# A two-layer local-attention block: masks, sums of squares and gate spread as own steps, with new step orders on every engine

**Trace summary.** The page is one execution under the profiler, slowest core; times in us unless marked ns, Lnnn a source line. Parts: engine busy times, 40 slices in busy tenths (PEclk is TensorE's granted clock), DMA queues, the critical chain, the costliest instruction groups (busy, mean ns, idle before and its releaser), DMA issues.

```text
span 826.8 us, 20278 instructions
## 1 busy us (share of the span) xinstructions
PE 739.7 (89%) x7391; PEld 544.2 (66%) x7391; DVE 642.8 (78%) x1575; ACT 651.9 (79%) x1543; POOL 560.0 (68%) x428
## 2 busy tenths in 40 slices
PE   5698799988999998898989999999989999998885
PEld 4576566665776766666667776666667767666753
DVE  4859886877897977778889887687889966867742
ACT  3166858889998976989897887888898988788863
POOL 2277791978987861786997872487899871877801
PEclk9999999999999999999999999999999999999996
DMA  7000000000000000000000100000000000000000
GB/s 246 2 14 15 1 2 1 1 2 2 1 2 27 2 1 27 2 2 2 2 1 2 27 1 27 2 2 2 1 2 2 15 1 15 1 2 2 2 14 13
DMA packets 12713, 10.05 MB, mean 12 GB/s; under 512 B 1088, under 2 KB 11720, under 8 KB 12616
## 3 DMA queue, kind: packets, MB, share of 16 engines
q1 hardware_dynamic: 12616, 8.77, 3.5%
HBM read 6.67 MB, written 2.10 MB: 11 GB/s over the span
## 4 chain that ended last, share of the span: by engine, by line
PE 37%; ACT 19%; POOL 19%; issue 12%; DVE 12%; DMA 1%; POOLq 0%; SPq 0%; ACTq 0%; DVEq 0%
ACT probs L1148 7%; PE pair L842 6%; POOL qk L1713 6%; POOL roots L1658 5%; PE dense L997 4%; PE mixed L888 4%; POOL qk L1704 3%; ACT probs_t L1156 3%; PE pair L928 2%; PE dense L988 2%; PE dense L985 2%; PE dense L1079 2%; PE dense L986 2%; PE dense L1082 2%; PE mixed L953 1%
## 5 line engine op out<-in xcount | busy, mean ns | idle before, releaser
L1658 POOL TENSOR_TENSOR roots<-powers,minus_half 128x16 f32<-128x16 f32 (+1 forms) x65 | 191.9, 2952 | 5.3
L1713 POOL TENSOR_TENSOR qk<-qk,turned_s 128x512 f32<-128x512 f32 x128 | 168.1, 1330 | 7.4 <-DVE turned_s L1592 5.4
L1148 ACT ACTIVATE probs<-pair,neg_max 128x128 f32<-128x128 f32 x512 | 139.2, 410 | 9.2 <-DVE neg_max L1409 8.5
L1592 DVE TENSOR_TENSOR turned_s<-dense,tables 128x512 f32<-128x512 f32 x128 | 87.5, 683 | 24.5 <-ACT qk L1273 22.9
L1079 PE MATMUL dense<-wq_hi,h_hi 128*128 128x512 f32 x192 | 90.3, 470 | 15.0 <-DVE turned_s L1592 7.6
L1704 POOL TENSOR_TENSOR qk<-qk,tables 128x512 f32<-128x512 f32 x64 | 83.1, 1302 | 29.4 <-ACT qk L1273 29.3
L1409 DVE TENSOR_REDUCE neg_max<-pair 128x4 f32<-128x512 f32 x128 | 81.1, 683 | 22.6 <-PE pair L928 22.3
L1269 ACT ACTIVATE squares<-dense 128x512 f32<-128x512 f32 x128 | 78.5, 615 | 19.0 <-PE dense L1082 13.7
L842 PE MATMUL pair<-eye_s,probs 128*128 128x128 f32 x512 | 76.0, 279 | 14.3 <-ACT probs L1148 13.9
L1597 DVE TENSOR_REDUCE powers<-squares 128x8 f32<-128x512 f32 x128 | 86.5, 676 | 0.0
L1391 DVE TENSOR_TENSOR qk<-qk,roots 128x1024 f32<-128x1024 f32 x64 | 82.3, 1287 | 1.0 <-POOL roots L1658 1.0
(11 more groups left out here) (210 smaller groups left out, 1782.1 us busy)
## 6 DMA issues: line engine op xcount, KB each, us to landing
x_in<-n_L_attn_embeddings_dram SPq DMA_DIRECT2D x8, 256.0 KB, 3.0
out_dram<-hn SPq DMA_DIRECT2D x8, 256.0 KB, 2.2
qk<-in_L_ffn_wqkv_dram SPq DMA_DIRECT2D x1, 1536.0 KB, 8.6
qk<-in_L_ffn_w_dram SPq DMA_DIRECT2D x1, 682.0 KB, 10.4
wo_s<-in_L_ffn_wo_dram SPq DMA_DIRECT2D x2, 256.0 KB
o_t<-in_L_wmod_dram SPq DMA_DIRECT2D x1, 384.0 KB, 4.3
band_s<-const_band_dram SPq DMA_DIRECT2D x1, 256.0 KB, 5.5
probs<-const_rotary_dram SPq DMA_DIRECT2D x1, 256.0 KB, 9.6
```

The source lines that it names most:

```text
L1148: last = act.activation(probs[:, ring, hh, :], banks[m][:, hh * P:(hh + 1) * P], ACT.Exp, bias=neg_max[:, ring, hh:hh + 1], scale=1.0)
L1592: dve.tensor_tensor(turned_s[:, t % 2, m, :].rearrange("p (h a b) -> p h a b", h=HEADS, a=2), halves[:, :, ::-1, :], rot(layer, t, 2 * m + 1),
L1658: return pool.tensor_tensor(to, of, minus_half[0:of.shape[0], 0:of.shape[-1]], ALU.pow)
L1713: pool.tensor_tensor(part, part, turned_s[:, t % 2, m, :], ALU.add).then_inc(added, 1)
```

**Timings so far.**

| what | value |
|---|---|
| median of 3 runs | 829.01 us |
| profiled execution, its own time | 828.6 us |
| span of its trace | 826.8 us |
| PE busy | 739.7 us, 89% |
| ACT busy | 651.9 us, 79% |
| DVE busy | 642.8 us, 78% |
| POOL busy | 560.0 us, 68% |
| chain that ended last | PE 37%, ACT 19%, POOL 19%, issue 12%, DVE 12% |

**Task.**

```python
# conditioning: six rows per sequence from silu(c) @ wmod: sa, ca, ga, sb, cb, gb
h = layernorm(x) * (1 + ca) + sa
diffs = h[:, 1:] - h[:, :-1]                       # steps between tokens
sims = cos(diffs, guides); g = softmax(2 * sims)   # 64 guide rows
blend = 0.6 * diffs / |diffs| + 0.4 * g @ guides
x = x + gate(ga) * weighted_mean_over_8_steps(blend, tanh(2 |diffs|))
y = layernorm(x) * (1 + cb) + sb
for layer in range(2):
    q, k, v = split(shift_token(y) @ wqkv)         # 8 heads of 64
    q, k = rotary_xpos(l2norm(q), l2norm(k))
    y = y + softmax(mask(8 * q @ k.T)) @ v @ wo    # windows of 64, own and the one before
    a, g = split(layernorm(shift_token(y)) @ w1 + b1)
    y = y + (a * gelu(g)) @ w2 + b2
out = x + gate(gb) * y
# gate(g) = sign(g) * max(|g|, 0.25)
```

**Change tried.** Six things are changed, and every list of ORDER and BANK_OF_USE are written anew.

1. The wide copy of the gates (a copy of 128x2048) leaves the step "wide" and becomes the step "spread", behind new.sims; the second gate's four small operations become "last", behind setup.dots.
2. The four copies of the turned gates from PSUM go from VectorE to ScalarE, behind new.mix; VectorE waits for them in the first new.gate.
3. ScalarE touches Exp right behind the first Silu. GpSimd's tables wait for the first new.sims.
4. The low weights are awaited where they are first used: two parts for the first unit's projections, the third for slot 3's and for the first ff.up.
5. The mask matmuls of attention, which opened the step "score", are steps of their own for each half, and the sum of squares of a projection tile, which closed the step "tile" on VectorE, is the step "norm".
6. At the tail, four steps "hold", each ten transposes into a bank that is free by then, stand between ff.stats, ff.norm and ff.up of the last unit. At the head, "warm" steps move by a place.

In the new lists the steps that both kernels have move by one to two places on average (518 of PE's 957 are at another place). The diff, without most of the lists:

```diff
@@ ORDER, pe, head @@
-        -1/3:new.stream -1/3:setup.warm.3 0/2:new.turn 0/2:proj.tile.0.0 0/2:proj.tile.0.1 0/2:proj.tile.0.2
+        -1/3:new.stream 0/2:new.turn -1/3:setup.warm.3 0/2:proj.tile.0.0 0/2:proj.tile.0.1 0/2:proj.tile.0.2
...
@@ ORDER, pe, tail @@
+        4/2:ff.down.0 4/2:ff.down.1 4/2:ff.down.2 4/2:a.project 4/2:store.turn 4/3:ff.stats 4/3:setup.hold.2
+        4/3:setup.hold.3 4/3:ff.norm 4/3:setup.hold.4 4/3:setup.hold.5 4/3:ff.up.1.0 4/3:ff.up.0.0 4/3:ff.up.1.1
...
@@ -869,6 +912,10 @@
 
                     for _ in range(WARM_TURNS):
                         pe.transpose(mixed[:, 0:P], eye_s[:, :], eye_s[:, :])
+                elif what == "hold":
+
+                    for _ in range(WARM_TURNS // 2):
+                        pe.transpose(pair[1][0][:, 0:P], eye_s[:, :], eye_s[:, :])
                 elif what == "gate":
                     pe.wait_ge(gates_wide, 1)
                     pe.wait_ge(dots_set, 1)
@@ -902,18 +949,21 @@
                     if m == 1 and past(2 * tau - 2):
                         pe.wait_ge(mix_normed, 2 * tau - 2)
                     turn_four(banks[m], lambda k: qk[s][:, t, m * INNER + k * P:m * INNER + (k + 1) * P]).then_inc(turned[m], 1)
+                elif what == "mask":
+
+                    m = step[3]
+                    pe.wait_ge(kept[m], tau + 1)
+                    if tau == 0:
+                        pe.wait_ge(masks_set, 1)
+                    rows = slice(DH * m, DH * (m + 1))
+                    for w in range(2):
+                        pe.matmul(banks[m][w * WIN:(w + 1) * WIN, :], eye_h[rows, rows],
+                                  mask_h[rows, t % 2, w, :].rearrange("p (o n) -> p o n", o=1).broadcast_to([WIN, 4, P]),
+                                  start=True, stop=False, skip_group_check=True)
                 elif what == "score":
 
                     pe.wait_ge(kept[0], tau + 1)
                     pe.wait_ge(kept[1], tau + 1)
-                    if tau == 0:
-                        pe.wait_ge(masks_set, 1)
-                    for m in range(2):
-                        rows = slice(DH * m, DH * (m + 1))
-                        for w in range(2):
-                            pe.matmul(banks[m][w * WIN:(w + 1) * WIN, :], eye_h[rows, rows],
-                                      mask_h[rows, t % 2, w, :].rearrange("p (o n) -> p o n", o=1).broadcast_to([WIN, 4, P]),
-                                      start=True, stop=False, skip_group_check=True)
                     for hh in range(4):
                         for w in range(2):
                             for m in range(2):
@@ -978,6 +1028,8 @@
                     at, n = HID_CHUNKS[step[2]]
                     base = (HID, 0)[step[3]]
                     pe.wait_ge(ff_hi, before + 1)
+                    if before == 0:
+                        pe.wait_ge(weights_ready, DEPTH + 1)
                     if refilled(i, slot, step):
                         pe.wait_ge(*read_before(i, slot, step))
                     to = bank(i, slot, step)[0:n, :]
@@ -1068,8 +1120,11 @@
                     return
                 t, m = step[2:]
                 pe.wait_ge(qkv_hi, before + 1)
+                if t == 0 and i == 0 and slot == 2:
+                    pe.wait_ge(weights_ready, DEPTH)
+                if t == 0 and i == 0 and slot == 3:
+                    pe.wait_ge(weights_ready, DEPTH + 1)
                 if t == 0 and m == 0 and i == 0 and slot == 2:
-                    pe.wait_ge(weights_ready, 3)
                     pe.wait_ge(wo_in, 16 * 3 * DEPTH)
                 rows = slice(t * P, (t + 1) * P)
                 if refilled(i, slot, step):
@@ -1110,10 +1165,18 @@
                 if step[1] == "silu":
                     act.wait_ge(row_in, 16)
                     act.activation(crow, crow, ACT.Silu).then_inc(silu_done, 1)
+                    act.wait_ge(halves_set, 1)
+                    act.activation(spare_a[:, 1:2], three_halves[:, 0:1], ACT.Exp)
                 elif step[1] == "hi":
                     layer = step[2]
                     act.wait_ge(w_in, 32)
                     act.activation(wq_hi[:, layer, :], stage_q[:, layer, :], ACT.Copy).then_inc(weights_hi, 1)
+                elif step[1] == "gate":
+                    act.wait_ge(gates_turned, 1)
+                    for k in range(4):
+                        last = act.activation(gate_a[:, 4 * k:4 * k + 4, :].rearrange("p s d -> p (s d)"),
+                                              pair[k // 2][k % 2][:, :], ACT.Copy)
+                    last.then_inc(gates_set, 1)
 
             def attention(i, slot, step):
                 s, layer, before = att(i, slot)
@@ -1352,24 +1415,18 @@
                     for row in (MOD_CA, MOD_CB):
                         last = dve.tensor_scalar(mod[:, row, :], mod[:, row, :], 1.0, None, ALU.add)
                     last.then_inc(mod_set, 1)
-                elif what == "wide":
-
-                    own = Chain(gate_self, 0)
+                elif what in ("wide", "last"):
+
+                    own = Chain(gate_self, 0 if what == "wide" else 4)
                     dve.wait_ge(mod_self, 1)
-                    for row in (MOD_GA, MOD_GB):
-                        gate = mod[:, row, :]
-                        own.done(dve.tensor_scalar(sign, gate, 0.0, 2.0, ALU.is_ge, ALU.mult))
-                        own.done(dve.scalar_tensor_tensor(gate, gate, -1.0, gate, ALU.mult, ALU.max))
-                        own.done(dve.tensor_scalar(gate, gate, 0.25, None, ALU.max))
-                        own.done(dve.scalar_tensor_tensor(gate, sign, -1.0, gate, ALU.add, ALU.mult))
+                    gate = mod[:, MOD_GA if what == "wide" else MOD_GB, :]
+                    own.done(dve.tensor_scalar(sign, gate, 0.0, 2.0, ALU.is_ge, ALU.mult))
+                    own.done(dve.scalar_tensor_tensor(gate, gate, -1.0, gate, ALU.mult, ALU.max))
+                    own.done(dve.tensor_scalar(gate, gate, 0.25, None, ALU.max))
+                    own.done(dve.scalar_tensor_tensor(gate, sign, -1.0, gate, ALU.add, ALU.mult))
+                elif what == "spread":
                     dve.tensor_copy(gate_wide, mod[:, MOD_GA, :].rearrange("p (s o) -> p s o", o=1)
                                     .broadcast_to([P, n_seq, P])).then_inc(gates_wide, 1)
-                elif what == "gate":
-                    dve.wait_ge(gates_turned, 1)
-                    for k in range(4):
-                        last = dve.tensor_copy(gate_a[:, 4 * k:4 * k + 4, :].rearrange("p s d -> p (s d)"),
-                                               pair[k // 2][k % 2][:, :])
-                    last.then_inc(gates_set, 1)
                 elif what == "lo":
                     layer = step[2]
                     dve.wait_ge(weights_hi, layer + 1)
@@ -1534,6 +1591,8 @@
                 elif what == "gate":
 
                     own = Chain(z.stepped, base + 10)
+                    if unit == 0:
+                        dve.wait_ge(gates_set, 1)
                     for k in range(2):
                         dve.wait_ge(*filled_at(i, slot, (NEW, "sum"), k))
                         src = bank(i, slot, (NEW, "sum"), k)
@@ -1592,6 +1651,10 @@
                     dve.tensor_tensor(turned_s[:, t % 2, m, :].rearrange("p (h a b) -> p h a b", h=HEADS, a=2),
                                       halves[:, :, ::-1, :], rot(layer, t, 2 * m + 1),
                                       ALU.mult).then_inc(empty(i, slot, step), 1)
+                elif what == "norm":
+                    t, m = step[2:]
+                    tau = 4 * before + t
+                    dve.wait_ge(squared, 2 * tau + m + 1)
                     if past(tau - 3):
                         dve.wait_ge(qk_rooted, tau - 3)
                     dve.tensor_reduce(powers[:, t, 8 * m:8 * m + 8],
@@ -1642,6 +1705,7 @@
                     pool.tensor_copy(mask_h[:, :, :, :], masks_s).then_inc(masks_set, 1)
                 elif what == "tables":
                     pool.wait_ge(table_in, 112)
+                    pool.wait_ge(new_sets[0].sims, 1)
                     for l in range(DEPTH):
                         for m in range(2):
                             scale = scales_s[:, l, m, :].rearrange("p (o a b) -> p o a b", o=1, a=2)
```

More of the change, by code:

```diff
@@ L60 @@
[L60 to L64, removed]
@@ L110 @@
[L110 to L113, removed]
-        2/1:proj.tile.3.2 2/2:a.turn.0.1 2/2:a.turn.1.1 2/2:a.turn.0.0 2/2:a.turn.1.0 2/2:proj.tile.0.0
@@ new lines @@
+        2/3:ff.stats 2/3:a.turn.3.1 2/3:a.out.0 2/3:a.out.1 2/3:proj.tile.0.2 2/3:a.mask.2.1 2/3:a.turn.2.0
+        2/3:a.mask.3.1 2/3:a.turn.3.0 2/3:proj.tile.2.1 2/3:new.turn 2/3:a.mask.2.0 2/3:a.score.2 2/3:a.mask.3.0
+        2/3:a.score.3 2/3:new.dots 2/3:a.flip.2.0 2/3:a.flip.2.1 2/3:proj.tile.3.0 2/3:a.mix.2.0 2/3:a.flip.3.0
+        2/3:a.flip.3.1 2/3:a.mix.2.1 2/3:a.mix.3.0 2/3:a.mix.3.1 3/0:a.turn.0.1 2/3:a.out.2 2/3:proj.tile.3.1
```

(92 more changed lines are left out.)

741 lines of the change are left out of this document (385 added, 356 removed).

**Predicted.** It took one chain to bound the head, TensorE the middle and one unit's ff chain at half clock the tail. Head 4.3, middle 4.5 and tail 1.2 us gave 829.0 - 10 = 819 us, range 810 to 826.

**Effect.** The edit hardly moved the run time (-0.43%).

The changed kernel took 826.14 us (median of five runs, 825.05 to 826.54) against 829.01 us before: ratio 0.9957, 95% interval 0.9944 to 0.9969. It is faster by 0.43%, where 1.2% was forecast. The span of its trace is 823.6 us, against 826.8.

The account below looks back on a forecast made before the run.

Parts of the forecast that it names:

- the middle: Span between head and tail, bound by TensorE: no TensorE work removed, part of 14.5 idle us per 200 filled; 4.5 us gain.
- head: Start of the kernel, one chain up to the first projections: 1.4 + 1.1 + 1.3 - 2.0 + 2.5 = 4.3 us gained.
- tail: Last unit's ff chain at half clock: holds save about 2.4 us, last two overrun by 1.2; net about 1.2 us.
- masks issued while the other half's copy is awaited: Middle, attention: masks issued during that wait fill some of TensorE's idle time; part of the 4.5 us.
- the sums of squares: Middle, projection tiles: PSUM tiles released by an unchanged multiply while the sum moves fill some idle time; part of 4.5 us.
- The strongest way to the slow side: Middle: new lists put steps ahead of what they wait for, 2% more idle, about 833 us; slower given 0.07.
- the dots: Head: with the wide copy behind new.sims on VectorE, they start about 1.4 us sooner.
- The small column operations: Head: 0.41 us each beside GpSimd's tables, estimated at half once the tables wait; about 1.1 us over five.
- The table load: Head: the 1.28 us table load leaves the chain, counted as 1.3 us gained.
- The gate matmuls ahead of mix: Head: they start later and mix waits behind them, estimated to take 2 us back.
- the gate copies: Head: 2.48 us on VectorE go to ScalarE, where they overlap new.sum; counted as 2.5 us gained.

**Why the prediction was wrong on the middle, and how head and tail came out.**

**The main cause.** The change gained less than forecast because it split the mask matmuls of attention into one step for each half of the heads and put other work between masks and scores. In the kernel before, four mask matmuls stand right ahead of their scores and add 0.17 us to them (1.21 us with the masks, 1.04 without). In the changed kernel 34 groups of masks, mostly of two, have transposes, projections or attention sums behind them and take 0.33 us each, while the two masks left ahead of the scores cost as much as four did. With only this undone, all four masks of a tile right ahead of their scores, the kernel took 815.4 us (ratio to before 0.9823, interval 0.9807 to 0.9838) where the changed kernel took 826.1. In the opposite direction, the old step lists (with the new head and tail) and every tile's masks apart, which makes 37 such groups, took 837.7 us, and the same lists with the masks together 825.4.

That small matmuls on different quarters of the array run at once is what the Trainium skill says in "TensorE: Matmul & The Clock Gate", Part 3 on packing small matmuls: matmuls at different tile positions run concurrently in one array. The trace agrees with it here: four mask matmuls that each last 0.40 us are through in 0.24 us from the first start to the first score.

**The step that failed: the middle, put at 4.5 us of gain.** The prediction said that no TensorE work is removed and that masks issued while the other half's copy is awaited would fill some of the idle time. It took an unchanged number of matmuls for an unchanged cost. The waits did shrink (idle time on the same 450 us of work: 31.8 us before, 27.8 after), but the same matmuls covered 10.4 us more of TensorE (420.9 to 431.3). In an engine that is busy 93% of the time, 4 us of waits filled are no match for 10 us of work added: that stretch took 459.1 us instead of 452.7. Measured over the whole middle, from the cast ahead of the first projections to the last attention sum, the change lost 2.5 us (a lead of 4.6 became 2.1) instead of gaining 4.5.

**The rest of the middle was undersized.** With the masks together the new lists are 10.0 us faster than the old ones with the same head and tail (815.4 and 825.4 us; 8.0 by their traces). So reordering was worth more than the 4.5 us forecast; 5.5 of it lies between the first projections and those of the third layer pass, which took 97.0 us instead of 102.4. How much of it belongs to the sums of squares, which the prediction named beside the masks, stays open: put back behind their multiplies in the new lists they made 847.4 us out of 815.4, while the old lists do without the split at 825.4. The strongest way to the slow side, lists that put steps ahead of what they wait for, did not come about: TensorE's idle time fell and did not rise.

**The head, put at 4.3 us, came out at 4.6** at the cast ahead of the first projections. Term by term: the dots began 1.0 us sooner (12.88 us instead of 13.91, forecast 1.4), waiting now for GpSimd's differences. The small column operations gave 1.1 us as forecast: five of them had taken 0.38 to 0.41 us, and took 0.16 to 0.18 once GpSimd's table products waited for them. The table load gave 1.4 (forecast 1.3). The gate matmuls ahead of mix took back 1.4 and not 2.0, and the gate copies, now ScalarE's 2.03 us beside new.sum, gave 2.6 (forecast 2.5). What the prediction left out is the last step of the path: twenty transposes meant to hold the clock had been moved right ahead of the first projection matmul, which came 4.0 us sooner (40.23 us instead of 44.25) in the changed kernel. With the same head before other lists TensorE's clock fell to half ahead of these transposes, and the first projection matmul came only 1.7 to 2.8 us sooner. With the old lists behind it, 5.1 us of lead at the cast were 2.8 at the first projection matmul and 1.7 at the last attention sum, and the kernel gained 4.5 us in all, tail included. So the term was right in size up to the cast and too simply added.

**The tail, put at 1.2 us net, came out at 1.1** (25.1 us before, 24.0 after, from the last attention sum to the end), and that agreement is partly luck. In the changed kernel's trace the second pair of holds ran at a granted clock of 0.63 and held up the first ff matmul by 2.0 us (its input was there at 808.72 us, the matmul came at 810.76), against 1.2 us estimated. In the traces of the four other kernels with the holds the clock stayed up, and this stretch took 22.7 to 22.9 us, masks together or apart. In the kernel with the masks together the delay was 0.6 us, and taking the holds out of it cost 2.2 us by the traces and 3.7 by the timed ratios, whose interval of about 2 us to either side holds both. Why the clock fell in that one trace is not shown.

On such fillers the Trainium skill, "TensorE: Matmul & The Clock Gate", Part 4 on PE-mode transpose, says that transposes do not count as busy for the clock in the same way as matmuls. This case differs: with forty transposes of a 128x128 identity as the only added work the granted clock read 1.00 from 796 to 803 us, and without them 0.65 and 0.50. In the changed kernel it fell in spite of them, to 0.50 from 808 to 810 us, but came back to 1.00 by 811 us with nothing but transposes running on TensorE since 807.17 us. The measurement decides.

**What to carry to other kernels.**

Matmuls that use only part of the array are cheap next to others that use it in the same way: before splitting a group of them off into a step that can be scheduled apart, measure from the start of the group to the start of the next work, for the whole group and for a part, with the same kind of work behind both, and weigh the difference times the number of groups against the idle time that can be filled. On an engine that is over 90% busy, compare busy time over the same work before and after; if it rose with an equal number of instructions, overlap inside the engine was lost. A gain at the head is read at the first matmul that it is meant for and not at the step before it, and booked only as far as the steps behind let it through, so run head and middle apart.

**What had not been expected of the hardware.**

- Two 64x64 mask matmuls of one half and four of both halves took the same 0.33 to 0.34 us when work on all 128 rows stood behind them. Right ahead of the 64x64 scores, two and four again cost the same: 1.21 us with the scores, where the scores alone took 1.04.
- The score matmuls seemed to suffer too (88.0 us covered before, 94.8 in the changed kernel, 99.5 with all tiles' masks apart), without any change of their own order. It is no loss of its own: behind two masks the first score starts after 0.02 us, behind four after 0.24, and both blocks end 1.21 us after their first mask. The scores begin earlier and end no sooner.
- GpSimd's eight table products took 3.35 us when they ran beside VectorE's small operations, and 5.90 us when they ran beside its large copies and subtractions; VectorE's small ones took 0.38 to 0.41 us beside them and 0.16 to 0.18 alone.
